# The start of a cross-attention kernel: context loaded by key groups, the key weight first, the context's low part on VectorE

### Which function is being tuned?

```python
def _L0_xattn_ref(Q, K, V, W_Q, b_Q, W_K, b_K, W_V, b_V, W_O, b_O):
    q = _split_heads(Q @ W_Q + b_Q)
    k = _split_heads(K @ W_K + b_K)
    v = _split_heads(V @ W_V + b_V)
    scores = jnp.einsum('bhqd,bhkd->bhqk', q, k) * inv_sqrt_dk
    weights = jax.nn.softmax(scores, axis=-1)
    out = jnp.einsum('bhqk,bhkd->bhqd', weights, v)
    ...
    return combined @ W_O + b_O
...
x = x + _L0_xattn_ref(_layernorm(x, axis=-1), ctx_1024, ctx_1024, ...)   # x (32, 64, 256), ctx (32, 1601, 256)
x = x + _L0_attn_ref(_layernorm(x, axis=-1), ...)
x = x + _L0_ffn_ref(_layernorm(x, axis=-1), ...)
```

### What was edited?

The one transfer of batch 0's context becomes four, one for each group of keys, each with its own semaphore; ScalarE casts a group when that group is here. The weight of keys gets a semaphore of its own, and the bias of keys is loaded between the weights of keys and of values. VectorE splits the weight of keys, then makes the low part of the four context groups of batch 0, which was GpSimd's work; GpSimd keeps that of batch 1. The weight of values is split by VectorE after it has kept the low part of the second key group. TensorE starts its first key group after the key weight's split and the first context group's low part. Some semaphores are merged. The arithmetic is the same.

```diff
         bqs = sb("bqs", [P, NC], F32)
-        kv_in, ident_here, bias_in, wq_in, row_in = (
-            sem(n) for n in ("kv_in", "ident_here", "bias_in", "wq_in", "row_in"))
+        k_in, v_in, bias_in, wq_in, row_in = (
+            sem(n) for n in ("k_in", "v_in", "bias_in", "wq_in", "row_in"))
+        ctx_part = [sem(f"ctx_part{g}") for g in range(NG - 1)] + [ctx_full[0]]
         x_in = [sem(f"x_in{i}") for i in range(XC)]
         scaled = sem("scaled")
-        split, ident16_set, spread_set = sem("split"), sem("ident16_set"), sem("spread_set")
-        stat, aggr, eps_in, rstd_in, normed = sem("stat"), sem("aggr"), sem("eps_in"), sem("rstd_in"), sem("normed")
+        split = sem("split")
+        stat, aggr, rstd_in, normed = sem("stat"), sem("aggr"), sem("rstd_in"), sem("normed")
         turned, copied, q_ps, q_hi, q_lo = sem("turned"), sem("copied"), sem("q_ps"), sem("q_hi"), sem("q_lo")
...
             def _(sp):
-                sp.dma_start(ctxT[0][:, :, :], ctx_of(0)).then_inc(ctx_full[0], 16)
+                for g in range(NG):
+                    w = slice(512 * g, 512 * g + GW[g])
+                    sp.dma_start(ctxT[0][:, :, w], ctx_of(0)[:, :, w]).then_inc(ctx_part[g], 16)
                 for i in range(XC):
...
                 pool.wait_ge(keys.k_rows_set[0], 1)
-                split_ctx(0)
-                pool.wait_ge(ctx_split, NG)
-                pool.wait_ge(eps_in, 1)
+                pool.wait_ge(scaled, 1)
 
...
 
-                dve.wait_ge(kv_in, 32)
-                dve.tensor_copy(wkh[:], wk_s[:]).then_inc(split, 1)
-                dve.tensor_copy(wvh[:], wv_s[:]).then_inc(split, 1)
-                dve.wait_ge(split, 2)
-                dve.tensor_tensor(wkl[:], wk_s[:], wkh[:], ALU.subtract).then_inc(split, 1)
-                dve.tensor_tensor(wvl[:], wv_s[:], wvh[:], ALU.subtract).then_inc(split, 1)
-                dve.wait_ge(bias_in, 48)
+                def low_ctx(g):
+
+                    w = slice(512 * g, 512 * g + GW[g])
+                    dve.wait_ge(ctx_high, g + 1)
+                    dve.tensor_tensor(cTl[0][:, :, w], ctxT[0][:, :, w], cTh[0][:, :, w],
+                                      ALU.subtract).then_inc(ctx_split, 1)
+
+                def halves(n, here, whole, high, low):
+                    dve.wait_ge(here, 16)
+                    dve.tensor_copy(high[:], whole[:]).then_inc(split, 1)
+                    dve.wait_ge(split, 2 * n + 1)
+                    dve.tensor_tensor(low[:], whole[:], high[:], ALU.subtract).then_inc(split, 1)
+
+                halves(0, k_in, wk_s, wkh, wkl)
+                for g in range(NG):
+                    low_ctx(g)
+                dve.wait_ge(bias_in, 64)
                 for i in range(nk):
                     keep_low(i)
+                    if i == 1:
+                        halves(1, v_in, wv_s, wvh, wvl)
                     statistics(2 * i)
...
                 dve.wait_ge(aggr, NTT)
-                dve.tensor_scalar(veps[:], mv[:, :, 1], EPS, None, ALU.add).then_inc(eps_in, 1)
+                dve.tensor_scalar(veps[:], mv[:, :, 1], EPS, None, ALU.add).then_inc(scaled, 1)
                 dve.wait_ge(wq_in, 16)
-                dve.wait_ge(ident_here, 16)
                 dve.tensor_scalar(wq_s[:], wq_s[:], float(DK) ** -0.5, None, ALU.mult).then_inc(scaled, 1)
...
                                       ALU.subtract, ALU.mult).then_inc(normed, 1)
-                dve.tensor_copy(ident16[:], ident[:]).then_inc(ident16_set, 1)
+                dve.tensor_copy(ident16[:], ident[:])
                 spread_to = spread[:, :].rearrange("p (q e d) -> p q e d", e=2, d=DK)
...
                 for e in range(2):
-                    dve.tensor_copy(spread_to[:, :, e, :], unit[:, :, DK - e:DK - e + 1].to_broadcast([P, 4, DK])
-                                    ).then_inc(spread_set, 1)
-                dve.wait_ge(scaled, 2)
+                    dve.tensor_copy(spread_to[:, :, e, :], unit[:, :, DK - e:DK - e + 1].to_broadcast([P, 4, DK]))
+                dve.wait_ge(scaled, 3)
                 for o in range(NC):
...
                     w = slice(512 * g, 512 * g + GW[g])
-                    if g == 0:
+                    if q == 0:
+                        act.wait_ge(ctx_part[g], 16)
+                    elif g == 0:
                         act.wait_ge(ctx_full[q], 16)
...
 
-                for dst, src in ((wk_s, wk), (wv_s, wv)):
-                    act.dma_start(dst[:], src.rearrange("(c p) n -> p c n", p=P)).then_inc(kv_in, 16)
-                for dst, src in ((bq_c, bq), (bk_c, bk), (bv_c, bv)):
+                act.dma_start(wk_s[:], wk.rearrange("(c p) n -> p c n", p=P)).then_inc(k_in, 16)
+                act.dma_start(bk_c[:], bk).then_inc(bias_in, 16)
+                act.dma_start(wv_s[:], wv.rearrange("(c p) n -> p c n", p=P)).then_inc(v_in, 16)
+                for dst, src in ((bq_c, bq), (bv_c, bv)):
                     act.dma_start(dst[:], src).then_inc(bias_in, 16)
-                act.dma_start(ident[:], ident_in).then_inc(ident_here, 16)
+                act.dma_start(ident[:], ident_in).then_inc(bias_in, 16)
                 for g in range(NG):
                     split_ctx(0, g)
-                act.wait_ge(bias_in, 48)
+                act.wait_ge(bias_in, 64)
                 for i in range(nk):
...
                         act.copy(xnT[:, c, 512 * n:512 * n + 512], ps_q[k % 4][:, :]).then_inc(copied, 1)
-                act.wait_ge(scaled, 2)
+                act.wait_ge(scaled, 3)
                 for o in range(NC):
...
 
-                pe.wait_ge(split, 4)
+                pe.wait_ge(split, 2)
                 for i in range(nk):
...
                         pe.wait_ge(out_ring["V"], u - 3)
+                    if u == 0:
+                        pe.wait_ge(split, 4)
                     value_matmuls(pe, ps_t[(nk + u) % 4], wvh, wvl, cTh[0], cTl[0], u).then_inc(in_ring["V"], 1)
-                pe.wait_ge(ident_here, 16)
+                pe.wait_ge(bias_in, 64)
                 for c in range(NC):
...
                 pe.wait_ge(copied, NC * NQ)
-                pe.wait_ge(scaled, 1)
+                pe.wait_ge(scaled, 2)
                 for o in range(NC):
```

### What did one profiled run look like?

The page is one execution under the profiler, slowest core; times in us unless marked ns, Lnnn a source line. Parts: engine busy times, 40 slices in busy tenths (PEclk is TensorE's granted clock), DMA queues, the critical chain, the costliest instruction groups (busy, mean ns, idle before and its releaser), DMA issues. The chain is left out here.

```text
span 1565.2 us, 54993 instructions
## 1 busy us (share of the span) xinstructions
PE 1486.2 (95%) x23996; PEld 1113.9 (71%) x23996; DVE 1076.4 (69%) x2198; ACT 989.3 (63%) x1741; POOL 284.3 (18%) x229
## 2 busy tenths in 40 slices
PE   5989999999999999999999999999999769999997
PEld 3557777777777777777777777777767548778876
DVE  5476666666666666666666666666688877777761
ACT  3446666677666666666767766666665555656552
POOL 4341111222111111111122211111110101111100
PEclk9999999999999999999999999999999979999999
DMA  6454444444445444444444444444434100000000
GB/s 205 129 144 110 115 123 117 124 119 121 114 115 147 112 110 110 110 120 118 122 120 118 121 116 113 138 122 110 102 79 104 63 1 8 8 8 8 8 8 14
DMA packets 84254, 150.74 MB, mean 96 GB/s; under 512 B 41744, under 2 KB 50208, under 8 KB 84016
## 3 DMA queue, kind: packets, MB, share of 16 engines
q1 hardware_dynamic: 82896, 146.65, 35.3%
q10 hardware_dynamic: 1120, 0.59, 0.1%
HBM read 64.29 MB, written 4.19 MB: 44 GB/s over the span
## 5 line engine op out<-in xcount | busy, mean ns | idle before, releaser
L774 DVE TENSOR_REDUCE mx<-ring 128x1 f32<-128x512 f32 x768 | 493.1, 685 | 168.8 <-PE ring L933 167.1
L738 ACT ACTIVATE PR<-sc 128x512 f32<-128x512 f32 (+1 forms) x832 | 451.4, 597 | 156.6 <-PE sc L961 148.4
L183 DVE SCALAR_TENSOR_TENSOR Kl<-ring,bk_c,Kh 128x512 f16<-128x512 f32 x240 | 152.1, 635 | 171.3 <-ACT Kh L178 170.9
L961 PEld LDWEIGHTS sc<-QS,KS 128*128 128x128 f16 (+1 forms) x3328 | 216.2, 99 | 73.3 <-ACT PR L738 2.4
L961 PE MATMUL sc<-QS,KS 128*128 128x128 f16 (+1 forms) x3328 | 255.6, 220 | 2.4 <-ACT PR L738 1.5
L933 PE MATMUL ring<-KS,QS 96*128 96x512 f16 x768 | 235.4, 382 | 2.9 <-DVE mx L774 2.7
L977 PE MATMUL out_ps<-PR,V 128*32 128x64 f32 x13312 | 233.2, 221 | 1.1 <-ACT PR L738 1.1
L178 ACT ACTIVATE Kh<-ring,bk_c 128x512 f16<-128x512 f32 x240 | 139.7, 595 | 132.7 <-PE ring L156 132.7
L977 PEld LDWEIGHTS out_ps<-PR,V 128*32 128x32 f32 x13312 | 196.7, 110 | 36.9 <-issue 23.0
L675 POOL TENSOR_TENSOR split<-ctx_w,split 128x1024 f16<-128x1024 f32 (+1 forms) x60 | 102.7, 1712 | 423.6 <-ACT split L701 412.2
L190 ACT COPY V<-ring 128x512 f32<-128x512 f32 (+1 forms) x217 | 120.5, 555 | 89.5 <-PE ring L171 89.5
(11 more groups left out here) (237 smaller groups left out, 2064.7 us busy)
## 6 DMA issues: line engine op xcount, KB each, us to landing
ctx_w<-in_ctx_T SPq DMA_DIRECT2D x32, 1601.0 KB, 7.7
KS<-Kh SPq DMA_DIRECT2D x512, 100.1 KB, 2.5
KS<-Kl SPq DMA_DIRECT2D x256, 100.1 KB, 2.6
QS<-q_rows SPq DMA_DIRECT2D x192, 16.0 KB, 1.9
xN<-in_x SPq DMA_DIRECT2D x4, 512.0 KB, 10.6
out_dram<-res SPq DMA_DIRECT2D x8, 256.0 KB, 2.1
q_rows<-qh SPq DMA_DIRECT2D x2, 512.0 KB, 2.6
q_rows<-ql SPq DMA_DIRECT2D x2, 512.0 KB, 3.1
```

The costliest lines, as they stand in the source:

```text
L183: return dve.scalar_tensor_tensor(Kl[:, o, w], bank[:, 0:GW[g]], bk_c[:, o:o + 1], Kh[:, o, w], ALU.add, ALU.subtract)
L738: act.activation(PR[p_buf(b, t)][0:m, 512 * (j % 2):512 * (j % 2) + 512], sc[j % SC][0:m, :], ACT.Exp).then_inc(exped, 1)
L774: dve.tensor_reduce(mx[:, p, g:g + 1], bank[:, :], AX.X, ALU.max).then_inc(out_ring["B"], 1)
L961: last = pe.matmul(sc[j % SC][0:r, P * i:P * i + P], KS[b.par][:, p, P * t:P * t + r], QS[b.n % 3][:, p, :], start=True, stop=True)
```

### How fast was the old version?

| what | before |
|---|---|
| median of 3 timed executions | 1566.08 us |
| the profiled execution's own time | 1567.07 us |
| its span | 1565.2 us |
| TensorE matmul busy | 1486.2 us (95%) |
| VectorE busy | 1076.4 us (69%) |
| ScalarE busy | 989.3 us (63%) |
| GpSimd busy | 284.3 us (18%) |
| TensorE busy from 0 to 17.30 us | 0.00 us |
| TensorE busy from 17.30 to 28.00 us | 10.70 us |
| transfers from 8.00 to 17.30 us | 359 GB/s |

### What did the forecast say?

TensorE was taken to bound most of the span but to stand idle at the start; a first matmul 8.3 us sooner less 1.0 us for the values' weight split gave 1566.1 - 7.3 = 1558.8 us, range 1555.5 to 1561.5.

### Faster or slower?

The kernel now needs 0.53% less time.

The kernel after takes 1559.25 us (median of 5, 1557.60 to 1559.66); the kernel before, timed beside it, 1566.08 us (1565.46 to 1569.97). The ratio is 0.9947 with a 95% interval of 0.9935 to 0.9959, so it is faster. The profiled execution of after took 1558.25 us, its span is 1556.4 us, 8.8 us less than before's 1565.2.

What follows compares the result with a forecast made beforehand.

Steps and rivals of the forecast that it cites:

- two of its terms: Start and path to the normed x: first matmul some 8.3 us sooner, about 1.0 us given back by the values' weight split.
- What holds up the start: First matmul waits 17.30 us, ended by VectorE's fourth weight operation; GpSimd's context low parts end just before, at 16.70.
- operations of 0.92 us would be about 0.6: Ahead of the first matmul: key weight's cast and low part about 0.6 us each without GpSimd beside them.
- Data at 5.5 to 6.5 us: Kernel start: key weight and first context group, a third of the context, land then, against about 8.2 and 8.0.
- The first matmul at about 9, 8.3 us sooner: TensorE's start: after data, key weight's cast and low part, and first group's low part, at about 9, not 17.30.
- slow this a little: VectorE's operations ahead of the first matmul: GpSimd's memset slows them a little, no size given.
- the other terms of the prediction: Ahead of the first matmul: cast and low part of key weight, about 0.6 us each; first group's low part, about 1.2.
- 1.0 us given back by the values' weight: VectorE before the normed x: the values' weight split, moved in between, adds about 1.0 us.
- the tight engine up to the normed x: From the first key group to the normed x at 36.20, VectorE limits, with its old work plus the split.
- 7.3 was forecast at this point: At the normed x: 8.3 - 1.0 = 7.3 us sooner than 36.20.
- All behind it moves along: After the normed x: queries, keys of batch 1, attention and tail all come 7.3 us sooner.
- The way to the other side: Before the attention: split loads and small rows delay x and attention's first transfers, VectorE's statistics wait, lead lost; 1567.5 us.

### Why was the prediction right?

The prediction was 1558.8 us in a range of 1555.5 to 1561.5, by a first matmul 8.3 us sooner, of which 1.0 us is given back. Measured were 1559.25 us, a ratio of 0.9947 (0.9935 to 0.9959) to before's 1566.08. The mechanism held; two of its terms were mis-sized and nearly cancelled, and part of the median's 6.8 us is a higher granted clock, so the closeness of the number is partly luck.

**The main cause.** TensorE's first matmul waited 17.30 us, and 7.56 of them, up to 17.25, were four VectorE operations that split the two weights while GpSimd subtracted the low parts of the context. VectorE's operations waited for GpSimd's, each ending 0.3 to 0.55 us behind a subtraction's end: with nothing changed but GpSimd's subtractions given to VectorE, the four took 2.1 us and the first matmul started at 13.28 us; at equal granted clock that kernel took about 4 us less than before (1562.80 to 1563.53 us against 1567.07 to 1567.51 at 0.987), though the medians, over different clocks, are 1565.79 and 1565.94. The loads, with the merged semaphores, brought the first matmul to 11.32 (that kernel is after with the values' weight split first), and the values' weight taken off the chain to 9.85. So the 7.45 us are 4.02 for the blocking less the low part that VectorE now does itself, 1.96 for the loads and 1.47 for the order, in this sequence of steps. In another sequence the shares differ: the loads alone gave 1.55 us, and the order also takes VectorE's work out from beside GpSimd: with the low parts back on GpSimd, but loads and order kept, the first matmul was at 10.41, only 0.56 us later than in after, and the kernel took 1559.49 us. Any two of the three parts give about 6.0 us or more of the 7.45 (with one context transfer, 6.6). The order alone was not run.

**What holds up the start.** The prediction said that TensorE stands still for 17.3 us on the fourth weight operation, and that GpSimd's low parts end just before it. That held. It noted that operations of 0.92 us would be about 0.6 without GpSimd beside them, and they were 0.69. It did not say that the two long casts (1.92 and 2.35 us, 0.42 each without GpSimd) were waits on GpSimd, which is the main cause; its sum didn't need that, since it was made from the operations that are left. The same wait on GpSimd came back in the memset, below, where it was needed.

**Data at 5.5 to 6.5 us.** The prediction expected the key weight and the first context group by then, once the context came in groups. The key weight was there at 5.51 us and the first group's cast started at 5.56, right behind ScalarE's table load, so that group may have been here sooner. Right: the unchanged 256 KB weight landed 4.8 us after its issue and not 7.5, and with the 1.6 MB context put back into one transfer, and nothing else changed, it was here at 8.29.

**The first matmul at about 9, 8.3 us sooner.** It came at 9.85, 7.45 us sooner. The mis-sized term is GpSimd's memset, which was to "slow this a little". With the data at 6.0, the middle of its range, the other terms of the prediction come to 8.4, so about 0.6 us was left for the memset. It cost 1.84: the cast took 2.33 us and not 0.6, as it got through only once the memset was over, and with the memset put behind the normed x the cast took 0.43 us and the first matmul started at 8.01. The data at 5.51, at the early end, hid part of this.

**1.0 us given back by the values' weight.** The prediction took VectorE for the tight engine up to the normed x and charged it the whole split of the values' weight. The split took 1.1 us, and in both kernels VectorE had no idle time from its operation on the second key group to the end of the statistics, so that held. VectorE's operation on the first key group came 7.48 us sooner, that on the second 8.17 (15.19 and not 23.36), that behind the split 7.18 (17.58 and not 24.76), and the normed x 7.2. So the split cost what was foreseen, but only 0.25 us of the 7.45 are missing at the normed x, as TensorE's second key group came faster after its start. In before:

```profile
20.69 1.06 PE L156 MATMUL ps_t<-split,wkl 128*128 128x512 f16 x2
23.36 0.75 DVE L183 SCALAR_TENSOR_TENSOR Kl<-ps_t,bk_c,Kh 128x512 f16<-128x512 f32 x1 [0.99 <-ACT Kh L178]
```

and in after:

```profile
13.21 0.78 PE L156 MATMUL ps_t<-split,wkl 128*128 128x512 f16 x2
15.19 0.75 DVE L183 SCALAR_TENSOR_TENSOR Kl<-ps_t,bk_c,Kh 128x512 f16<-128x512 f32 x1 [0.30 <-ACT Kh L178]
```

The pair of matmuls took 1.06 us and 0.78 at the same place of the second key group. Why is not shown: the granted clock reads 1.00 over both. Two errors, 0.85 us too much at the start and 0.75 too much given back, nearly cancelled, by luck: 7.3 was forecast at this point and 7.2 measured.

**All behind it moves along.** It did, and gained a little: 7.8 us at the keys of batch 1, 8.2 at the first softmax, 8.8 in the span of the profiled executions. What was gained goes with the granted clock. While x is turned it is 0.50 (1.2 GHz) for over 6 us in before and under 4 in after, and the way from the normed x to the keys of batch 1 took 24.36 us at a mean of 0.86 and 23.80 at 0.93; with the values' weight split first it took 22.43 at 1.00. From there to the first softmax it was 33.81 us at 0.95 and 33.41 at 0.99. The medians differ by 6.8 us, less than the two spans, as before's profiled execution lay 1.0 us above its median and after's 1.0 us below. Against before's eight executions at after's clock of 0.989 (1564.31 to 1565.94 us, 1564.8 in the middle) after's median is 5.6 us lower. So of the 6.8 us about 1.2 go with the clock, a term that the prediction doesn't have. Both figures are rough, as a step of 0.001 in the clock goes with 1.1 to 1.5 us. Whether the change brought the higher clock, and why 5.6 is less than the 7.2 at the normed x, is open.

**The way to the other side.** It was that small rows and a later x would hold VectorE's statistics up, and the lead be lost. x's transfers were issued 1.8 us later (3.04 and not 1.23), but none of VectorE's waits in the first 60 us of after was for x. It did not come about.

### What carries over to other kernels?

When an operation of VectorE lasts several times what the same shape lasts elsewhere in the trace, look at what GpSimd does in the same microseconds before looking at its inputs; giving GpSimd's work to VectorE can shorten VectorE's own chain. Cutting a large first transfer also brings in the small ones beside it sooner, but it pays only when the engine that is to use them is free: here 2.8 us of earlier data gave 0.87, as GpSimd's memset held up VectorE's cast until 7.84 us. A gain of a few microseconds in a kernel whose executions differ by the granted clock needs its landmarks read from the trace as well as the median, and its executions compared with those of the other kernel at the same clock: with the low parts given to VectorE alone the medians differ by 0.15 us, and the executions at equal clock by about 4.

### What did the runs show of the hardware that was not expected?

- A GpSimd memset, which reads nothing, held up a cast from fp32 to fp16 on VectorE until it ended: 2.33 us, against 0.43 with the memset moved. The Trainium skill, in "SBUF — State Buffer", section "Who interferes with whom", lists casts among the operations that can enter a two-port mode and then contend with GpSimd; this agrees.
- The mean granted clock of one kernel (before with the low parts given to VectorE) varied between executions on the same chip from 0.983 to 0.989, and its time from 1566.54 to 1560.32 us. Before ranged over 0.985 to 0.989 and 1564.31 to 1570.00 us. All five executions of after, all four of the kernel with one context transfer and all four of that with the low parts back on GpSimd had 0.989; with the values' weight first they ranged from 0.985 to 0.989. Whether the earlier start keeps the clock up, or this is chance of which executions were taken, is open.
- A pair of 512-column matmuls took 1.06 us at the start of the key projections and 0.59 a few microseconds later, in before and in after, while the granted clock reads 1.00 over both stretches. So that column did not show this step.
